# Attention on one core: key-sum reciprocals in pieces, the stacking transfers awaited head by head, rows of maxima sent by ScalarE

**Trace summary.** The page is one execution under the profiler, slowest core; times in us unless marked ns, Lnnn a source line. Parts: engine busy times, 40 slices in busy tenths (PEclk is TensorE's granted clock), DMA queues, the critical chain, the costliest instruction groups (busy, mean ns, idle before and its releaser), DMA issues.

```text
span 3087.7 us, 38338 instructions
## 1 busy us (share of the span) xinstructions
PE 2821.6 (91%) x14300; PEld 2207.9 (72%) x14330; DVE 1640.5 (53%) x2297; ACT 1169.8 (38%) x1858; POOL 906.6 (29%) x763
## 2 busy tenths in 40 slices
PE   7787878778787879999999999999999999999998
PEld 5565656556565647888888888888887777777775
DVE  4655465554646463444443443434466656665766
ACT  3433343342434342434344443434433333333331
POOL 2554545544545451113021130302212112202100
PEclk8898989888888889999999999999999999999998
DMA  4132222322222234001010100103120000101001
GB/s 160 43 85 73 69 56 69 76 69 56 69 83 48 78 88 165 14 34 48 0 48 0 48 28 20 48 0 109 61 63 34 28 28 28 41 19 36 28 28 41
DMA packets 54372, 163.55 MB, mean 53 GB/s; under 512 B 9696, under 2 KB 10720, under 8 KB 44640
## 3 DMA queue, kind: packets, MB, share of 16 engines
q1 hardware_dynamic: 54240, 161.79, 17.1%
HBM read 85.73 MB, written 25.17 MB: 36 GB/s over the span
## 4 chain that ended last, share of the span: by engine, by line
PE 83%; SPq 6%; DVE 5%; DMA 3%; issue 2%; ACT 0%; POOL 0%; DVEq 0%
PE bank L818 45%; PE bank L844 11%; SPq L434 6%; PE bank L395 4%; PE bank L474 4%; PE bank L564 4%; PE bank L983 3%; DVE Of L584 3%; PE bank L520 3%; PE bank L608 3%; PE bank L410 2%; DMA QK<-stage 2%; PE bank L575 1%; DVE negmax L481 1%; PE bank L294 1%
## 5 line engine op out<-in xcount | busy, mean ns | idle before, releaser
L818 PE MATMUL bank<-h,up 128*128 128x512 f32 x6144 | 1431.5, 391 | 0.3 <-issue 0.3
L818 PEld LDWEIGHTS bank<-h,up 128*128 128x128 f32 x6144 | 1149.9, 188 | 240.8 <-issue 1.0
L481 DVE TENSOR_REDUCE negmax<-bank 128x1 f32<-128x512 f32 x512 | 346.2, 688 | 329.9 <-PE bank L474 325.4
L533 ACT ACTIVATE PT<-bank 128x512 f32<-128x512 f32 x512 | 302.9, 596 | 375.6 <-PE bank L520 371.1
L474 PE MATMUL bank<-QK 96*128 96x512 f32 x512 | 247.2, 483 | 211.0 <-DMA QK<-stage 131.3
L844 PE MATMUL bank<-hidden,dn 128*128 128x512 f32 x1536 | 367.6, 389 | 0.0
L835 ACT ACTIVATE act<-bank 128x512 f32<-128x512 f32 x256 | 153.2, 598 | 493.7 <-PE bank L818 345.3
L874 DVE TENSOR_TENSOR prod<-bank,act 128x512 f32<-128x512 f32 x128 | 88.5, 692 | 472.4 <-PE bank L818 472.4
L844 PEld LDWEIGHTS bank<-hidden,dn 128*128 128x128 f32 x1536 | 288.3, 188 | 59.8
L318 POOL TENSOR_TENSOR nrm<-nrm 128x4 f32<-128x4 f32 x69 | 20.1, 291 | 917.8 <-DVE nrm L308 914.2
L474 PEld LDWEIGHTS bank<-QK 96*128 96x128 f32 x512 | 115.3, 225 | 229.0 <-issue 135.9
(11 more groups left out here) (119 smaller groups left out, 3073.5 us busy)
## 6 DMA issues: line engine op xcount, KB each, us to landing
QK<-stage SPq DMA_DIRECT2D x384, 128.0 KB, 2.3
xr<-x SPq DMA_DIRECT2D x24, 1024.0 KB, 4.8
xn<-x SPq DMA_DIRECT2D x23, 1024.0 KB, 4.8
x<-xr SPq DMA_DIRECT2D x16, 1024.0 KB, 3.9
rawB<-wB SPq DMA_DIRECT2D x16, 768.0 KB, 5.7
rawC<-wC SPq DMA_DIRECT2D x16, 512.0 KB, 3.6
out<-xr SPq DMA_DIRECT2D x7, 1024.0 KB, 3.9
QK<-mrow SPq DMA_DIRECT2D x256, 2.0 KB
```

The costliest lines, as they stand in the source:

```text
L481: dve.reduce_max(negmax[:, c:c + 1], shared_bank(b, ("score", n, j))[:, :], AX.X, negate=True).then_inc(s_nm, 1)
L533: act_.activation(PT[k % 2][:, 2 * half:2 * half + 2, hh], bank[E_BANK[r % 2]][:, :].rearrange("p (t q) -> p t q", t=2), ACT.Exp).then_inc ...
L818: mm = pe.matmul(bank[to][:, :], up[:, p, a, D * half + 128 * kt:D * half + 128 * kt + 128], h[:, par, c, kt], start=(k == 0), stop=(k == 11))
```

**Timings so far.**

| | before |
|---|---|
| time, median of 3 runs (lowest to highest) | 3082.52 us (3079.73 to 3088.35) |
| time of the profiled execution | 3089.5 us |
| its span | 3087.7 us |
| TensorE busy | 2821.6 us (91%) |
| VectorE busy | 1640.5 us (53%) |
| ScalarE busy | 1169.8 us (38%) |
| GpSimd busy | 906.6 us (29%) |
| mean granted TensorE clock | 0.945 of full |
| attention part, 93 to 1190 us: TensorE busy | 870.57 us of 1097.00 |
| one sequence, 490.7 to 630.0 us: TensorE, VectorE busy | 111.78 and 77.00 us of 139.30 |

**Reference program.**

```python
def _attention(x, W_q, W_k, W_v, W_o):
    b, l, dm = x.shape
    d_head = dm // N_HEADS
    scale = sqrt(N_HEADS / dm)
    def split(y):
        return y.reshape(b, l, N_HEADS, d_head).transpose(0, 2, 1, 3)
    q = split(x @ W_q.T)
    k = split(x @ W_k.T)
    v = split(x @ W_v.T)
    attn = jax.nn.softmax(scale * jnp.einsum('bnqd,bnkd->bnqk', q, k), axis=-1)
    o = jnp.einsum('bnqk,bnkd->bnqd', attn, v)
    o = o.transpose(0, 2, 1, 3).reshape(b, l, dm)
    return o @ W_o.T
...
a_alpha = (t @ attn_alpha_w.T)[:, None, :]
x = x + a_alpha * _attention(_ada_rmsnorm(x, t, attn_gamma_w, attn_beta_w), W_q, W_k, W_v, W_o)
```

**Change tried.** The reciprocal of the key sums was one operation on 512 columns, for each second octet; it becomes four operations on 128 columns, made at steps 7 and 0, and the product with them moves from step 7 of octets 2, 4, 6 to step 2 of octets 3, 5, 7. The twelve stacking transfers are issued by heads rather than by slots, and counted on a semaphore for each head, for which the first score of that head waits. The rows of maxima are transposed into 4 partitions of 256 columns (before, 8 of 128) and sent by ScalarE in two transfers, the high part before the low one is made, rather than by SyncE in four.

```diff
@@ stack
-            for s, pair in enumerate((slice(0, 3, 2), slice(1, 3), slice(0, 4, 3))):
-                for hh in range(4):
+            for hh in range(4):
+                for s, pair in enumerate((slice(0, 3, 2), slice(1, 3), slice(0, 4, 3))):
                     sp.dma_start(QK[32 * s:32 * s + 32, g % 2, :, hh].bitcast(F),
                                  stage[32 * hh:32 * hh + 32, pair].bitcast(F)
-                                 ).then_inc(s_stk[g % 2], 16)
+                                 ).then_inc(s_stk[g % 2][hh], 16)
@@ scores
-            if o % 2 == 0 and j == 0:
-                pe.wait_ge(s_stk[i], STACK * (o // 4 + 1))
             hh, qt = j // 2, j % 2
+            if o % 2 == 0 and qt == 0:
+                pe.wait_ge(s_stk[i][hh], STACK * (o // 4 + 1))
@@ rows
-            pe.transpose(to[0:8, 0:128], negmax[:, c:c + 8], ident[:, :]).then_inc(s_mt, 1)
+            for qt in range(2):
+                mm = pe.transpose(to[0:4, 128 * qt:128 * qt + 128], negmax[:, c + 4 * qt:c + 4 * qt + 4], ident[:, :])
+            mm.then_inc(s_mt, 1)
@@ rows_place
-        def rows_place(sp, b, n):
+        def rows_place(act_, b, n):
             o, (i, u) = OCT * b + n, place_of(n)
-            sp.wait_ge(s_ml, o + 1)
-            for a in range(2):
-                for qt in range(2):
-                    c = 256 * u + 128 * qt
-                    sp.dma_start(QK[96 + a:97 + a, i, 0, :, c:c + 128].bitcast(F),
-                                 mrow[4 * qt:4 * qt + 4, a].bitcast(F)).then_inc(s_mr, 16)
+            for a, made in ((0, s_mh), (1, s_ml)):
+                act_.wait_ge(made, o + 1)
+                act_.dma_start(QK[96 + a:97 + a, i, 0, :, 256 * u:256 * u + 256].bitcast(F),
+                               mrow[:, a].bitcast(F)).then_inc(s_mr, 16)
@@ key_sums
             pe.wait_ge(s_acc, 3 * o + 3)
-            if k % 2 == 0:
-                at_least(pe, s_of, GR * b + k // 2)
+            at_least(pe, s_rec, 2 * o)
@@ reciprocals, group_norm
+        def reciprocals(dve, b, k, part):
+
+            o, c = OCT * b + k, 256 * (k % 2) + 128 * part
+            if part == 0:
+                dve.wait_ge(s_sum, o + 1)
+                if k % 2 == 0:
+                    at_least(dve, s_oh, GR * b + k // 2)
+                    at_least(dve, s_ol, GR * b + k // 2)
+            dve.reciprocal(Of[:, c:c + 128], bank[SUM_BANK][:, c:c + 128]).then_inc(s_rec, 1)
+
         def group_norm(dve, b, g):
             n = GR * b + g
-            dve.wait_ge(s_sum, OCT * b + 2 * g + 2)
-            at_least(dve, s_oh, n)
-            at_least(dve, s_ol, n)
-            dve.reciprocal(Of[:, :], bank[SUM_BANK][:, :]).then_inc(s_rec, 1)
             dve.wait_ge(s_PV, OCT * b + 2 * g + 2)
-            dve.wait_ge(s_rec, n + 1)
+            dve.wait_ge(s_rec, 4 * n + 4)
             dve.tensor_tensor(Of[:, :], bank[PV_BANK][:, :], Of[:, :], ALU.mult).then_inc(s_of, 1)
@@ act_A
                     if r == 4 and (k + 1 < OCT or not last):
                         rows_hi(act_, b, k + 1)
+                        rows_place(act_, b, k + 1)
...
-                    if r == 2 and k in (3, 5, 7):
+                    if r == 3 and k in (3, 5, 7):
                         group_hi(act_, b, (k - 3) // 2)
@@ dve_A
-                    if r == 7 and k in (2, 4, 6):
-                        group_norm(dve, b, (k - 2) // 2)
+                    if r == 7 and k > 0:
+                        reciprocals(dve, b, k - 1, 0)
+                    if r == 0 and k > 1:
+                        reciprocals(dve, b, k - 2, 1)
+                    if r == 2 and k in (3, 5, 7):
+                        group_norm(dve, b, (k - 3) // 2)
...
+            reciprocals(dve, b, OCT - 2, 1)
+            for part in range(2):
+                reciprocals(dve, b, OCT - 1, part)
             group_norm(dve, b, 3)
```

More of the change, by code:

```diff
@@ L27 @@
 OCT = 2 * GR
-ROWS = 4 * 16
+ROWS = 2 * 16
 EPS = 1e-6
@@ L36 @@
 Q_SLOTS = 2 * BURST
-STACK = 12 * 16
+STACK = 3 * 16
 JOBS_FIRST = (["Q0", "V0", "V2", "Q1"],
@@ L126, in build @@
         Of = place("Of", [128, L], F, X + 20 * KB)
-        mrow = place("mrow", [8, 2, 128], R, X + 22 * KB)
+        mrow = place("mrow", [4, 2, 256], R, X + 22 * KB)
         modraw = place("modraw", [128, MODS, D], F, X + 8 * KB)
@@ L168, in build @@
         s_store = sem("s_store")
-        s_stk = [sem(f"s_stk{i}") for i in range(2)]
+        s_stk = [[sem(f"s_stk{i}{hh}") for hh in range(4)] for i in range(2)]
         s_wB = [sem(f"s_wB{i}") for i in range(2)]
@@ L494, in rows_hi @@
             at_least(act_, s_mr, ROWS * o)
-            act_.activation(mrow[:, 0], shared_bank(b, ("row", n, 0))[0:8, 0:128], ACT.Copy).then_inc(s_mh, 1)
+            act_.activation(mrow[:, 0], shared_bank(b, ("row", n, 0))[0:4, 0:256], ACT.Copy).then_inc(s_mh, 1)
         def rows_lo(dve, b, n):
@@ L499, in rows_lo @@
             dve.wait_ge(s_mh, o + 1)
-            dve.tensor_tensor(mrow[:, 1], shared_bank(b, ("row", n, 0))[0:8, 0:128], mrow[:, 0],
+            dve.tensor_tensor(mrow[:, 1], shared_bank(b, ("row", n, 0))[0:4, 0:256], mrow[:, 0],
                               ALU.subtract).then_inc(s_ml, 1)
-        def rows_place(sp, b, n):
+        def rows_place(act_, b, n):
             o, (i, u) = OCT * b + n, place_of(n)
-            sp.wait_ge(s_ml, o + 1)
-            for a in range(2):
-                for qt in range(2):
-                    c = 256 * u + 128 * qt
-                    sp.dma_start(QK[96 + a:97 + a, i, 0, :, c:c + 128].bitcast(F),
-                                 mrow[4 * qt:4 * qt + 4, a].bitcast(F)).then_inc(s_mr, 16)
+            for a, made in ((0, s_mh), (1, s_ml)):
+                act_.wait_ge(made, o + 1)
+                act_.dma_start(QK[96 + a:97 + a, i, 0, :, 256 * u:256 * u + 256].bitcast(F),
+                               mrow[:, a].bitcast(F)).then_inc(s_mr, 16)
         def shifted(pe, b, k, r):
@@ L670, in stage_k @@
             def stage_k(g, which):
-                act_.wait_ge(s_stk[(g + 1) % 2], STACK * (2 * b + (g + 1) // 2 + 1))
+                if which == 0:
+                    for hh in range(4):
+                        act_.wait_ge(s_stk[(g + 1) % 2][hh], STACK * (2 * b + (g + 1) // 2 + 1))
                 stage_hi(act_, jobs, b, g, which)
@@ L775, in sp_A @@
             for k in range(OCT):
-                if k + 1 < OCT or not last:
-                    rows_place(sp, b, k + 1)
                 if k % 2 == 1 and (k < 4 or not last):
@@ L1272, in _ @@
                 stack(sp, g)
-                if g == 0:
-                    rows_place(sp, -1, OCT)
             for b in range(B - 2):
@@ L1377, in _ @@
             rows_hi(act_, -1, OCT)
-            act_.wait_ge(s_stk[0], STACK)
+            rows_place(act_, -1, OCT)
+            for hh in range(4):
+                act_.wait_ge(s_stk[0][hh], STACK)
             for which in range(2):
```

**Estimate beforehand.** TensorE was taken to set the attention's pace, stopped by the score matmul's waits for stacking and row maximum. Savings of 110 + 40 + 12 + 40 less 5, about 197 us, gave 2885 us, range 2835 to 2945.

**After the run.** Run time went down by 7.3%.

The kernel takes 2859.16 us (median of 4 runs, 2858.59 to 2860.57), against 3083.03 us for the kernel before, timed beside it: a ratio of 0.9272, 95% interval 0.9258 to 0.9287. That is 224 us less. The profiled spans differ by 229.9 us (3087.7 and 2857.8 us).

What follows compares the result with a forecast made beforehand.

Steps and rivals of the forecast that it cites:

- Stacking: Score matmul's 23 waits for the stacking transfers in the attention: 110 of 119.4 us were to go.
- Reciprocals: Score matmul's waits for the row maximum, queued behind VectorE's 3.36 us reciprocal: 40 of 79.6 us were to go.
- Ends of the sequences: End of each sequence: two reciprocal pieces instead of the whole save about 1.5 us, 12 us in all.
- Clock: TensorE in the attention: with most stops gone, more work runs at 2.4 GHz, saving 40 us.
- Rows of maxima: ScalarE held perhaps 1.9 us per octet by two issues and a wait for VectorE, mostly absorbed: 5 us loss.
- The rival: ScalarE's issues and wait delay exponentials 1.9 us in all 64 octets; time ends near 3110 us; chance of slower 0.02.

**Why the prediction was right in its range, and which step missed.**

The main cause of the 224 us is that TensorE no longer stands for a stacking of twelve transfers when it needs three of them. With only the stacking issued and awaited by heads the kernel took 2942.01 us, 140 us less; with the whole change but for that part it took 2992.10 us, so 133 us of the gain hang on it. The waits for the stacking, 131.3 us over the whole span before, are 0.3 us in the changed kernel.

The forecast was 2885 us (2835 to 2945) and the time is 2859.16 us, 26 us below it. Point by point, with TensorE's waits and busy time over the whole span:

- Stacking: 110 us were to go, of 119.4 us of waits; 131.0 us went. All of the 119.4 us went, and the first two waits, 11.9 us, lay ahead of the stretch that had been counted. That the later heads come at the pace at which they are wanted was right: the issues of a head take 1.9 us, and at full clock two steps of TensorE take as long (in the kernel before, scores started 0.94 us apart there).
- Reciprocals: 40 us of the waits for the row maximum were to go, of 79.6 us. They fell to 39.3 us, but the transposition of the maxima, which had waited 0.6 us, waits 8.4 us, so 32.5 us went. The mechanism held: one piece of 128 columns takes 0.94 us in place of 3.36 us for all, and at most 3.1 us are waited at a time. With the reciprocals alone in pieces the kernel took 2985.84 us, 97 us less; beside the stacking by heads the same part brought only 34 us (2942.01 to 2908.16).
- Ends of the sequences: 12 us were put down for two pieces in place of the whole reciprocal; the waits of the output projection for the last group fell from 12.3 to 5.3 us, 7 us. Only the last sequence has a long wait there (6.4 us before, 5.3 us after); the seven others had waited about 0.8 us each, since TensorE had other products to make at that point.
- Clock: 40 us were put down. TensorE's busy time fell by 52.0 us with its work kept (the score matmul from 483 to 451 ns in the mean, the Q and K projection from 454 to 403), as the granted clock of the attention rose from 0.86 to 0.96. The clock had been read as 0.64 for 9.5 us behind a stop; 2.5 us of these were the stop itself, and behind it the clock was 0.68. With the stops of the kernel before filled by extra matmuls it was 1.00 there, so it was the stops that lowered it.
- Rows of maxima: **this is the step that missed.** The forecast was a loss of up to 5 us, by the two issues on ScalarE. The two other parts without this one took 2908.16 us, so that this part brings 49 us beside them. It had been overlooked that SyncE issues in the order of its program. Once TensorE no longer stands for the stacking, it asks for the rows of maxima while SyncE still has the stacking issues ahead of them to make: in the stretch from 93 us on the waits for the rows rose from 10.4 to 55.9 us with the stacking alone by heads, and were 45.5 us with the reciprocals in pieces as well. Two transfers in place of four, still by SyncE, took them to 27.5 us and the time to 2889.23 us; issued by ScalarE they took them to 4.7 us and the time to 2859.16 us. Where the stacking is awaited whole, this part was worth nothing (2992.10 us with it, 2985.84 us without). Over the whole span the waits for the rows are 53.5 us without this part and 4.7 us with it, 48.8 us less; beside that, the waits for the maxima are 10 us more and TensorE's busy time is 14 us less.

Measured so, the terms are 131.0, 32.5, 7.0 and 52.0 us, and 6.2 us for the rows of maxima (waits of 10.9 us before, 4.7 us after): 228.7 of the 229.9 us between the two profiled spans. Against the forecast, the stacking was sized 21 us too low, the clock 12 us and the rows 11 us; the waits for the maximum and the ends of the sequences were sized 7.5 and 5 us too high.

That the sum came within 26 us is in part luck. The first four terms, 202 us, were forecast of two parts of the change that together gave only 174 us, 28 us less: the waits for the rows rose from 10.9 to 53.5 us with them. The third part, forecast at a loss of 5 us, brought 49 us. The two errors have one cause, the overlooked queue, and offset each other because the third part takes those waits away again. The rival that ScalarE, held by its issues, would delay the exponentials in every octet did not come about: the shifted products waited 2.8 us for ScalarE in all.

What stays open: how much the reciprocals in pieces are worth in the full change, as the kernel with the two other parts alone was not run, and why they brought 97 us alone and 34 us beside the stacking by heads. With the stacking alone by heads the waits for the row maximum had already fallen to 46.4 us, so less was left to win; no run takes it further apart.

**What to carry to other kernels.**

When a long wait is taken away, look at what else stands behind the same queue: here the wait hid the rows of maxima, issued in order behind twelve other transfers, and a part worth nothing while the wait was there was worth 49 us once it was gone. A wait that shrinks is not always a gain: with only the reciprocals cut the waits for the stacking shrank by 36.7 us, while in the sequence looked at each stretch from the first transfer to the score that waits for the last stayed at 9.6 to 9.7 us. Have each consumer wait for the transfers that it needs, and issue them in the order in which they are used. Cut a long operation on an engine that others queue behind into pieces, even where the pieces cost more in sum (4 times 0.94 us for 3.36 us here), and judge parts of a change together as well as alone.

**What the runs showed of the hardware that was not expected.**

VectorE's subtraction of 128x512 for the low part of `h` (L355) takes 0.68 us, but 2.43 us where GpSimd was already adding key sums when it began. From the timeline of the changed kernel, 433 to 441.5 us (start us, us, engine, line, operation):

```profile
434.16 2.92 POOL L548 TENSOR_TENSOR acc<-acc,PT 128x1024 f32<-128x1024 f32 x1
434.18 0.68 DVE L355 TENSOR_TENSOR h<-xn,h 128x512 fp32r<-128x512 f32 x1
...
437.16 2.36 POOL L550 TENSOR_TENSOR acc<-acc,PT 128x1024 f32<-128x1024 f32 x1
437.64 2.43 DVE L355 TENSOR_TENSOR h<-xn,h 128x512 fp32r<-128x512 f32 x1
440.59 0.68 DVE L355 TENSOR_TENSOR h<-xn,h 128x512 fp32r<-128x512 f32 x1
```

The second subtraction, which began 0.48 us after GpSimd's addition, ended at 440.07 us, behind the end of that addition at 439.52 us; the third ran with GpSimd free. The first began together with an addition (0.02 us apart) and was not held up, but that addition took 2.92 us where the next took 2.36. So running at the same time does not decide it alone; in these rows the one that began clearly later was held. Behind the subtraction of 2.43 us stands the score with 2.59 us of waiting, so this is now one of the largest single stops. By the Trainium skill, GPSIMD Engine Reference, 1. Specifications, GpSimd's way to SBUF is shared with VectorE, with contention for instructions of two SBUF inputs, as this one is; the durations agree, though no run here moved the one away from the other to test it.
